# Two chunks' experts as one pipeline, with fewer signals from TensorE

**Profiler page.** One profiled execution on the slowest core, in us unless ns is written; L12 is line 12 of the kernel. 1 busy time (PEld: TensorE's weight loads), 2 busy tenths in 40 slices (PEclk: granted clock), 3 DMA queues, 4 the chain that ended last, 5 costly groups with the idle time before them and its releaser, 6 DMA issues.

```text
span 789.9 us, 12859 instructions
## 1 busy us (share of the span) xinstructions
PE 522.4 (66%) x3164; PEld 444.5 (56%) x3165; DVE 443.0 (56%) x1276; ACT 344.0 (44%) x760; POOL 570.6 (72%) x683
## 2 busy tenths in 40 slices
PE   4268925999879997684306870399996999970000
PEld 4263424999869996353204560289995999860000
DVE  6888222555547777485846873085552776762222
ACT  3453402656536565685106651156562665530000
POOL 3388876676767665889888888766675767667765
PEclk9999966999989999795557955599998999995555
DMA  7992114555446664111111111346655566532221
GB/s 265 440 393 106 44 50 122 176 199 189 162 140 206 191 189 150 43 44 43 42 50 44 45 47 45 101 150 195 198 170 159 170 204 176 170 113 70 66 60 53
DMA packets 54174, 108.28 MB, mean 137 GB/s; under 512 B 12560, under 2 KB 19952, under 8 KB 53232
## 3 DMA queue, kind: packets, MB, share of 16 engines
q1 hardware_dynamic: 37744, 74.13, 27.5%
q0 software_dynamic: 16384, 33.59, 14.7%
HBM read 51.00 MB, written 56.62 MB: 136 GB/s over the span
## 4 chain that ended last, share of the span: by engine, by line
PE 31%; issue 12%; POOL 12%; DVE 8%; ACT 4%; DMA 2%; POOLq 0%; SPq 0%; DVEq 0%; ACTq 0%
PE PS L1168 14%; POOL YG L503 11%; PE PS L1177 8%; PE PS L1071 8%; ACT swish L613 2%; DMA YG<-ys,row 1%; POOL spread L451 1%; DMA xrow<-xs 1%; DVE X L917 1%; DVE chosen L722 1%; DVE topi L716 1%; PE PS L1194 1%; DVE nmax L943 1%; ACT arow L594 0%; ACT hidT L577 0%
## 5 line engine op out<-in xcount | busy, mean ns | idle before, releaser
L477 POOL DMA_INDIRECT xs<-U,row x256 | 258.7, 1010 | 106.3 <-issue 76.3
L503 POOL DMA_INDIRECT YG<-ys,row x256 | 257.2, 1005 | 105.5 <-issue 81.0
L1168 PE MATMUL PS<-W,xT 128*128 x768 | 189.3, 391 | 0.1
L1168 PEld LDWEIGHTS PS<-W,xT 128*128 128x128 f32 x768 | 142.4, 196 | 19.0 <-issue 2.1
L865 DVE TENSOR_SCALAR glulin<-PS 128x512 f32<-128x512 f32 x96 | 66.3, 691 | 153.8 <-PE PS L1168 153.6
L581 ACT ACTIVATE swish<-glulin 128x512 f32<-128x512 f32 x96 | 60.6, 631 | 140.0 <-DVE glulin L865 140.0
L1177 PEld LDWEIGHTS PS<-W,hidT 128*128 128x128 f32 x768 | 99.6, 191 | 17.8 <-issue 13.4
L1177 PE MATMUL PS<-W,hidT 128*128 x768 | 102.5, 276 | 9.7 <-ACT hidT L577 9.7
L1071 PE MATMUL PS<-ident,xrow 128*128 128x128 f32 x384 | 61.1, 287 | 61.2 <-DMA xrow<-xs 31.9
L569 ACT ACTIVATE xT<-PS 128x512 f32<-128x512 f32 x96 | 56.4, 588 | 69.6 <-PE PS L1071 68.7
L917 DVE SCALAR_TENSOR_TENSOR X<-YG,wtop,X 128x128 f32<-128x128 f32 x144 | 39.2, 344 | 80.3 <-DMA YG<-ys,row 80.3
(11 more groups left out here) (162 smaller groups left out, 676.8 us busy)
## 6 DMA issues: line engine op xcount, KB each, us to landing
xrow<-xs SPq DMA_DIRECT2D x96, 256.0 KB
ys<-yrow SPq DMA_DIRECT2D x96, 256.0 KB
xs<-YG SPq DMA_DIRECT2D x6, 2048.0 KB, 13.7
W<-in_w12T SPq DMA_DIRECT2D x1, 6144.0 KB, 32.2
xs<-U,row POOLq DMA_INDIRECT x256
YG<-ys,row POOLq DMA_INDIRECT x256
out<-X SPq DMA_DIRECT2D x8, 256.0 KB, 2.4
X<-in_x SPq DMA_DIRECT2D x4, 256.0 KB, 3.5
```

The source lines that it names most:

```text
L477: pool.indirect_dma_start(out=xs[c], out_offset=bass.IndirectOffsetOnAxis(ap=row[:, i:i + 1], axis=0), in_=U[:, (c * CT + t) * H:(c * CT + ...
L503: pool.indirect_dma_start(out=YG[:, t * TOPK + k, :], out_offset=None, in_=ys[c], in_offset=bass.IndirectOffsetOnAxis(ap=row[:, i:i + 1], ...
L1168: last = te.matmul(h1, xT[:, s, q * P:(q + 1) * P], W[:, bass.ds(es[q], 2 * H)], start=True, stop=True)
```

**Old kernel.**

| what | value |
|---|---|
| time, median of 3 | 792.48 us |
| time of the profiled execution | 791.97 us |
| its span | 789.9 us |
| PE busy | 522.4 us (66%) |
| POOL busy | 570.6 us (72%) |
| DVE busy | 443.0 us (56%) |
| ACT busy | 344.0 us (44%) |
| granted clock, mean | 0.835 |

**Computes.**

```python
def ffn(x):                                     # 32 experts, 4 for each token
    t = rmsnorm(x) * scale
    vals, idx = top_k(t @ gate_w.T + gate_b, 4)
    w = softmax(vals)
    h1 = einsum('th,efh->tef', t, w1) + b1
    h = min(glu, 7) * sigmoid(1.702 * min(glu, 7)) * (clip(lin, -7, 7) + 1)
    return x + sum over the chosen e of w * (h @ w2[e].T) + combine @ b2
x = x + 0.5 * ffn(layernorm(x))
x = x + attention(layernorm(x))                 # q, k = softmax over the width
x = x + 0.5 * ffn(layernorm(x))
```

**Modification.** One call of the experts now runs the 48 steps of both chunks as one pipeline. The transfers of GpSimd are held to 0.36 steps for each DMA, with other semaphores. In a step TensorE signals once after both turns and once after both products, where it signalled four times; in attention it signals twice, where it signalled five times. The swish of a step is made one step later, and ScalarE has another order. The sums of the gathered rows of ten tiles, not twelve, are spread over the steps, and from step 28 on. The bias b2 of each chunk of part 1, and the rest of its routing, come right after its router, ahead of the next stage. In attention's code the new counts `qkv_turned` and `ctx_kv_done` stand where `qkv_done`, `a_turned`, `q_turned`, and `kv_done`, `ctx_done` stood; those lines are cut below.

```diff
-COMB_A = 1
-CTA = NG // 2
+COMB_A = NG + 4
+CTA = 10
...
                 def load(c, k, r):
-                    wait_count(sp, x_turned, k + (f * NGF + c * NG - 1))
+                    t0 = f * (NGF + 3) + c * NG
+                    wait_count(sp, turned, k + (t0 - 4 if c == 0 and isinstance(k, int) and k < 2 else t0 - 1))
...
                         if k >= STORE_LAG:
                             store(c, k - STORE_LAG, (k - STORE_LAG) % 2)
+                        elif c:
+                            store(c - 1, NG - STORE_LAG + k, (NG - STORE_LAG + k) % 2)
...
             def keep_to_experts(f, c, i):
-                k, part = divmod((42 * i - 50) // 10, 10)
-                g0 = f * NGF + c * NG
-                if part >= 8 and k <= NG:
-                    if k > 0:
-                        pool.wait_ge(h1_done, g0 + k)
-                elif part >= 3:
-                    if k > 2:
-                        pool.wait_ge(hid_turned, g0 + k - 2)
-                elif part >= 1 and k < NG:
-                    if k >= 0:
-                        pool.wait_ge(x_turned, g0 + k + 1)
-                elif k > 3:
-                    pool.wait_ge(y_done, g0 + k - 3)
+                k, part = divmod((36 * i + (2750 if c else -50)) // 10, 10)
+                if k < 1:
+                    return
+                if part >= 7 and k < NGF:
+                    pool.wait_ge(xT_ready, f * NGF + k + 1)
+                elif part >= 5 and k >= 3:
+                    pool.wait_ge(hidT_ready, f * NGF + k - 2)
+                elif part >= 2:
+                    pool.wait_ge(turned, f * (NGF + 3) + k + 1)
+                elif k > 1:
+                    pool.wait_ge(multiplied, f * (NGF + 2) + k - 1)
...
-                    if ph == NPHASE - 1 and t == 4:
-                        pool.wait_ge(b2_added, 2 * NCHUNK * NRG - 2)
...
-            def experts(f, c):
-                g0 = f * NGF + c * NG
+            def experts(f):
+                g0, t0, m0 = f * NGF, f * (NGF + 3), f * (NGF + 2)
                 def step(k, r, m):
                     s = 1 - r
-                    if live(k, 0, NG):
-                        act.wait_ge(x_turned, k + (g0 + 1))
-                        wait_count(act, h1_done, k + (g0 - 1))
-                        a.activation(xT[:, r, :], TP[r], ACT.Copy, bias=1.0).then_inc(xT_ready, 1)
-                    if live(k, 4, NG):
-                        act.wait_ge(y_done, k + (g0 - 3))
+                    if live(k, 4, NGF):
+                        act.wait_ge(multiplied, k + (m0 - 1))
                         wait_count(act, yrow_stored[r], (m + (g0 // 2 - 2)) * 16)
                         a.activation(yrow[:, r, :], YP, ACT.Copy).then_inc(yrow_ready, 1)
-                    if live(k, 3, NG):
-                        act.wait_ge(hid_turned, k + (g0 - 2))
-                        wait_count(act, y_done, k + (g0 - 4))
+                    if live(k, 2, NGF):
+                        act.wait_ge(glu_ready, k + (g0 - 1))
+                        wait_count(act, hid_ready, k + (g0 - 3))
+                        a.activation(swish[:, r, :], glu[:, r, :], ACT.Gelu_apprx_sigmoid).then_inc(swish_ready, 1)
+                    if live(k, 3, NGF):
+                        act.wait_ge(turned, k + (t0 + 1))
+                        wait_count(act, multiplied, k + (m0 - 2))
                         a.activation(hidT[:, s, :], HT, ACT.Copy).then_inc(hidT_ready, 1)
-                    if live(k, 1, NG):
-                        act.wait_ge(glu_ready, k + g0)
-                        wait_count(act, hid_ready, k + (g0 - 2))
-                        a.activation(swish[:, s, :], glu[:, s, :], ACT.Gelu_apprx_sigmoid).then_inc(swish_ready, 1)
+                    if live(k, 0, NGF):
+                        act.wait_ge(turned, k + (t0 + 1))
+                        wait_count(act, multiplied, k + (m0 - 1))
+                        a.activation(xT[:, r, :], TP[r], ACT.Copy, bias=1.0).then_inc(xT_ready, 1)
...
-            def experts(f, c, beside=()):
-                g0 = f * NGF + c * NG
+            def experts(f):
+                g0, t0, m0 = f * NGF, f * (NGF + 3), f * (NGF + 2)
...
-                    if live(k, 1, NG):
-                        dve.wait_ge(h1_done, k + g0)
+                    if live(k, 1, NGF):
+                        dve.wait_ge(multiplied, k + m0)
...
-                        wait_count(dve, hid_turned, k + (g0 - 2))
+                        if live(k, 3, NGF):
+                            dve.wait_ge(turned, k + (t0 + 1))
...
+                with dve.Fori(0, CTA // 2) as i:
+                    for j in range(4):
+                        step(i * 4 + (COMB_A + j), j % 2, Combine(i * 2 + j // 2, j // 2, i, 0, f) if j % 2 else None)
+                for k in range(COMB_A + 2 * CTA, NGF + 1):
                     step(k, k % 2)
...
-            add_b2(0)
-            experts(0, 0)
-            experts(0, 1)
+            add_b2(0, NCHUNK)
+            experts(0)
             combine(0, CTA, CT)
             attention(0, NCHUNK)
-            slots_a, rows_a, weights_a = route(NCHUNK, NCHUNK + 1, lambda: combine(NCHUNK - 1, CTB, CTB + 6))
+            slots, slots_to_rows, weights = route(NCHUNK, NCHUNK + 1, lambda: combine(NCHUNK - 1, CTB, CTB + 6))
+            slots(GT, CT)
+            slots_to_rows(GT, CT)
+            weights()
+            add_b2(NCHUNK, NCHUNK + 1)
             combine(NCHUNK - 1, CTB + 6, CT)
-            attention(1, NCHUNK + 2, lambda: (slots_a(GT, CT), rows_a(GT, CT), weights_a()))
-            slots_b, rows_b, weights_b = route(NCHUNK + 1, NCHUNK + 3)
-            experts(1, 0, [lambda: slots_b(GT, 2 * GT), lambda: slots_b(2 * GT, 3 * GT), lambda: slots_b(3 * GT, CT),
-                           lambda: rows_b(GT, CT), weights_b])
-            experts(1, 1)
-            add_b2(1)
+            attention(1, NCHUNK + 2)
+            slots, slots_to_rows, weights = route(NCHUNK + 1, NCHUNK + 3)
+            slots(GT, CT)
+            slots_to_rows(GT, CT)
+            weights()
+            add_b2(NCHUNK + 1, NPHASE)
+            experts(1)
             combine(NCHUNK, CTA, CT)
             combine(NPHASE - 1, 0, CT)
...
-                        turn(TP[r], xrow[:, r, :], GT).then_inc(x_turned, 1)
-                    if live(k, 3, NG):
+                        last = turn(TP[r], xrow[:, r, :], GT)
+                        if not live(k, 3, NGF):
+                            last.then_inc(turned, 1)
+                    if live(k, 3, NGF):
                         pe.wait_ge(hid_ready, k + (g0 - 2))
                         wait_count(pe, hidT_ready, k + (g0 - 3))
-                        turn(HT, hid[:, s, :], GT).then_inc(hid_turned, 1)
+                        turn(HT, hid[:, s, :], GT).then_inc(turned, 1)
...
-                        last.then_inc(h1_done, 1)
+                        if not live(k, 3, NGF):
+                            last.then_inc(multiplied, 1)
...
-                        last.then_inc(y_done, 1)
+                        last.then_inc(multiplied, 1)
...
                 pe.wait_ge(route_done, (f + 1) * NCHUNK)
-                if f == 0:
-                    pe.wait_ge(b2_added, NCHUNK * NRG)
-                for c in range(NCHUNK):
-                    experts(f, c)
+                pe.wait_ge(b2_added, (f + 1) * NCHUNK * NRG)
+                experts(f)
                 pe.wait_ge(yrow_ready, (f + 1) * NGF)
-                if f == 1:
-                    add_b2(1)
                 if f == 0:
                     pe.wait_ge(bias_ready, 3)
                     for c in range(NCHUNK):
-                        if c:
-                            pe.wait_ge(route_done, NCHUNK + c)
+                        pe.wait_ge(b2_added, (NCHUNK + c) * NRG)
                         attention(c)
                         route(NCHUNK + c)
+                        pe.wait_ge(route_done, NCHUNK + c + 1)
+                        add_b2(NCHUNK + c, NCHUNK + c + 1)
```

More of the change, by code:

```diff
@@ L247, in build @@
         xrow_loaded = [sem(f"xrow_loaded{r}") for r in range(2)]
-        x_turned = sem("x_turned")
+        turned = sem("turned")
         xT_ready = sem("xT_ready")
-        h1_done = sem("h1_done")
+        multiplied = sem("multiplied")
         glu_ready = sem("glu_ready")
@@ L269, in build @@
         arow_ready = sem("arow_ready")
-        a_turned = sem("a_turned")
         aT_ready = sem("aT_ready")
-        qkv_done = sem("qkv_done")
+        qkv_turned = sem("qkv_turned")
         nmax_ready = sem("nmax_ready")
@@ L275, in build @@
         v_copied = sem("v_copied")
-        q_turned = sem("q_turned")
         qT_ready = sem("qT_ready")
-        kv_done = sem("kv_done")
         kvd_ready = sem("kvd_ready")
-        ctx_done = sem("ctx_done")
+        ctx_kv_done = sem("ctx_kv_done")
         drec_ready = sem("drec_ready")
@@ L369, in experts @@
                             store(c, i * 2 + (lead + r - STORE_LAG), (r + STORE_LAG) % 2)
```

(125 more changed lines are left out.)

7 lines of the change are left out of this document (3 added, 4 removed).

**Outcome.** Run time went down by 1.7%.

The changed kernel takes 777.48 us (median of 4 runs, 776.68 to 778.84) where the kernel before takes 791.80 us beside it: a ratio of 0.9826, with a 95% interval of 0.9812 to 0.9841. That is 14.3 us less. The profiled execution took 778.84 us, with a span of 777.1 us.

The account below looks back on a forecast made before the run. TensorE was taken to pace the experts, GpSimd's row transfers to set the end elsewhere. Gains of 4 + 7 + 3 less 1 for attention make 13 us, so 779.5 us, range 769 to 791.

Parts of the forecast that it names:

- TensorE gains 9 us in part 0 and 11 in part 1: Experts: joining the chunks removes a drain and refill of about 5 us; part 1 goes from 184.5 to 173 us.
- 4 us are carried from part 0 into part 1: End of part 0: chunk 0's gather ends some 3 us after the experts, leaving about 4 of TensorE's 9 us.
- The last gather begins another 7 us earlier: End of part 1: the last gather, which began at 697.57 us, should begin another 7 us earlier.
- The moved b2 and routing cost nothing, attention's signals 1 us: b2 work falls where TensorE waits for GpSimd and should cost nothing; attention's later signals may cost 1 us.
- Without the wait for b2 some 3 us go: Last gather: its transfer of 4.16 us at 710.74 seems to wait for b2; without that wait about 3 us go.
- The later clip of glu could stretch each step: Expert steps: clip waits for the second product; 0.25 us on each of 96 steps gives about 803 us; slower 0.14.

**Why the prediction was right.**

The time forecast was 779.5 us, and 777.48 was measured; the range of 769 to 791 holds it. The main cause of the gain is that each part runs its two chunks as one pipeline, while GpSimd's transfers, at the faster pace, nearly keep up with it. From the first turn to the last product, part 0 went from 185.6 to 177.1 us and part 1 from 187.0 to 181.2. Neither half of this does it alone: with the faster pace alone the old kernel's time stayed where it was (a ratio of 0.9999, 0.9975 to 1.0023), and with the joined pipeline at the old pace the kernel was slower than before (1.0216). The rest of the gain is b2's earlier place: with b2 alone put back the kernel took about 3.8 us longer.

The forecast was a sum of four terms: part 1 begins 4 us earlier, the last gather another 7, a wait in that gather is worth 3, and attention costs 1. In the profiled executions part 1 began 4.4 us earlier and the last gather another 4.8, and that gather took 3.7 us less; no cost was seen in attention. The total, 12.9 us against 13, is nearer than the terms are, and in part this is luck.

Point by point:

- **TensorE gains 9 us in part 0 and 11 in part 1.** 8.5 and 5.8 were measured. The 11 came from a length of 184.5 us before and 173 after. The first took 691.72 us for the end of part 1, where the chain of the profile leaves TensorE; the last product ended at 694.1, so that the same sum should have given 14. The window that priced one drain and refill at 5 us was cut short of its last products in the same way. The 173 us took the seam between the chunks for free. The scatter of 64 transfers ended only at 584 us, 81 us into the part; with the load behind it, TensorE stood for 4.3 us and then ran at half clock for 5.4 us, so that the two steps there took 7.2 us too long. That is most of what lies between 173 and the 181.2 measured.
- **4 us are carried from part 0 into part 1.** Part 1 did begin 4.4 us earlier, but two errors cancelled. The forecast held the gather of chunk 0 for the limit. In fact the next gather waited for the experts' last rows: with that first gather 9.7 us earlier, by the pace alone, the next one began no sooner, and in the changed kernel GpSimd still stood for 1.07 us between the two. So GpSimd began its next work 7.1 us earlier, and 2.7 of these were lost between the parts.
- **The last gather begins another 7 us earlier.** 4.8 was measured: it began at 688.3 us, not 697.6, 9.2 us earlier in all. Here the gather of chunk 0 was the limit, as forecast: it ended 4 us behind the experts, one long issue of 2.58 us included, and the last gather followed it at once. That gather could begin only at 605.2 us, behind the last rows of chunk 0, which TensorE brought after its wait at the seam.
- **The moved b2 and routing cost nothing, attention's signals 1 us.** The moved work did cost. From the second gather of part 0 to the first turn of part 1 the kernel before took 190.9 us and the changed one 193.6. With b2 at the end again, and the routing left where the change put it, this took 192.5 us (192.1 where copies also broke up the additions); with the signals of before it took 193.1. So, by one profiled execution of each, b2's new place costs 1.1 to 1.5 us here, and attention's signals half a microsecond at most. The rest, 1.2 to 1.6 us, goes with the routing's new place, which was not tried alone. The 2.7 us lost show up as long issues in GpSimd's scatter: one of 2.00 us, where 0.96 is usual, beside eight additions on VectorE, one of 1.61 beside a routing product that now runs in one piece, and some shorter ones.
- **Without the wait for b2 some 3 us go.** The size came out near (the last gather took 3.7 us less, and the kernel took about 3.8 us longer with b2 put back), the mechanism was wrong, and so the size was luck. The transfer of 4.16 us did not wait for b2. It was held while VectorE worked off 24 additions in a row that had heaped up behind b2. With b2 at the end again an issue took 6.26 us beside 32 additions. With a copy of 0.15 us behind each of 24 of these, issues took about 1.0 us there and the last gather 84.5 us instead of 88.0. The time fell from 782.18 to 776.73 us (0.9874 and 0.9812 of the kernel before, each on its own chip), some of it in another place, in part 1 ahead of these additions.
- **The later clip of glu could stretch each step.** It did not: steps take 3.49 to 3.50 us before and after. With the signals of before put back the kernel took 781.21 us. VectorE then waited 3.98 us for the first gathered tile, and one step of each part took 7.6 to 7.7 us. With these sums two steps later the long steps were gone, but that kernel's times, 776.30 to 782.13 us, don't tell whether the signals themselves are worth anything.

**What to carry to other kernels.**

When two pipelines are joined, the drain and refill are saved only as far as the second one's input is there at the seam: find what delivers it, and count its time in steps. The same holds for what carries the first one's results away. A faster transfer that ends off the path gives nothing by itself (9.7 us earlier, 0 us gained), and can still be the condition for another gain. And where GpSimd issues transfers on the path, look at what VectorE runs beside it: a long row of additions there is better spread, or done before, than heaped up behind a late input. Work moved off the end of the path is not free where it lands: here 1.1 to 1.5 us of b2's gain were lost again between the parts.

**What the runs showed of the hardware.**

A long row of VectorE additions with two inputs in SBUF held back one issue of an indirect DMA on GpSimd until 0.8 us after the row was over: 6.26 us beside 32 additions, 4.16 beside 24, 2.58 to 3.37 beside 16, where 0.95 is usual. The first two issues in the rows of 24 and 32 still went through in about 1.0 us. Rows of eight did it only sometimes: one issue took 2.52 us, another 2.00, but in the last gather of the changed kernel all issues beside them took 0.94 to 1.08. With a copy out of PSUM of 0.15 us after each addition the issues took about 1.0 us. The Trainium skill, "SBUF — State Buffer", section "SBUF: two separate sides", says that a VectorE operation with two SBUF inputs and a GpSimd operation that reads SBUF lock each other out of a shared pair of ports, for the whole of one instruction. The runs agree that GpSimd can be held beside such operations, and go further: the hold lasted over many instructions. That it is this port was not shown by itself, nor why some rows of eight let the issues through.

TensorE's granted clock fell after the wait at the seam. Windows of the kernel after: before it, the wait, behind it, and later: length, then the busy us of PE, PEld, DVE, ACT and POOL, the granted clock, the DMA share and GB/s.

```profile
575.00:584.00 9.00, 9.00 (x62) 8.38 (x60) 4.72 (x8) 5.58 (x11) 7.11 (x7) 1.00 0.43 138
584.00:588.40 4.40, 0.12 (x2) 0.00 (x0) 1.98 (x3) 1.23 (x2) 0.06 (x1) 0.85 0.51 137
588.40:593.80 5.40, 5.36 (x17) 4.65 (x18) 0.00 (x0) 1.08 (x2) 0.00 (x0) 0.50 0.39 143
593.80:600.00 6.20, 6.20 (x46) 5.89 (x45) 3.37 (x6) 3.65 (x7) 0.00 (x0) 0.99 0.31 92
```

After 4.3 us without work the clock is at 0.50, its level of 1.2 GHz, for 5.4 us, and then back at 0.99, that of 2.4 GHz. Both together made the two steps at the seam 8.86 and 5.31 us long, where 3.49 is usual: 7.2 us for a wait of 4.3.
